# Attention inside a fused transformer layer: one wait for all of Q and K instead of a wait for each slice, and two deferred normalizations instead of three

## The chip, the cores and the metric

The kernel runs on the 8 cores of one Trainium2 chip. Each core computes one of 8 sequences, with all weights, and no core waits for another; they share the chip's memory. The metric is the device time of one execution in microseconds (us), set by the slowest core; the median over several executions is given. Engines in the profile: PE is TensorE's matmul, PEld its weight load, DVE is VectorE, ACT is ScalarE, POOL is GpSimd, SP is SyncE, which here only issues DMAs. Each engine takes its own instructions strictly in program order and meets the others through semaphores.

## What is computed

```python
xn   = layernorm(x)                              # x: 2048 x 1024 per core
q,k,v = split(xn @ w_in + b_in)                  # 16 heads of 64
S    = q k^T / 8 + alibi(head, key - query)      # causal
attn = softmax(S) v                              # per head
y = x + attn @ w_out + b_out + ffn(xn)           # ffn: ternary weights, int8 activations,
                                                 # silu(gate) * up, then down; inner width 4096
```

## The kernel before

Five stages follow each other: layer norm with activation quantization and V; attention; output projection; gate and up; down. The change touches attention only (`ph_attention`, from line 375), about 415 to 1320 us of the span.

Attention loops over 8 head pairs `hp`. A head pair starts with its **projections**: q and k of its two heads, transposed (128 rows, 64 per head; 2048 columns), in 8 groups of 8 matmuls (lines 448 and 452), one for each (q or k, 512 columns). A group accumulates in PSUM bank `qi % 4`, and ScalarE copies it out to SBUF in bfloat16 with the bias (line 462 for q, 466 for k). `qkv_order` sets the order of the groups, and `qk_ready` remembers each copy.

Then come the **score steps**, for two halves of the queries (`qh`). A block `j` is 512 queries; a step is a pair (j, ki), with a key tile `ki` of 128 keys. There are 9 to 28 steps in a half; early heads have short windows, so some steps have only the second head of the pair. In a step, for each head (`loc` 0 and 1):

- TensorE computes S (line 572) into bank 2, 3 or 4 for head 0, and 5, 6 or 7 for head 1, by step number modulo 3. Before it stand two waits: for the slices of q and k that it reads (`need`), and for the bank.
- ScalarE applies exp with the alibi bias (line 585); VectorE zeroes and masks at the diagonal (lines 595, 599).
- Two steps later TensorE multiplies with V (PV, line 502) into bank 0 (head 0) or bank 1 (head 1), both heads after a common wait. V has a column of ones, so row 64 is the softmax denominator.

When a block's last PV of a head is issued, `_norm_part1` puts ScalarE's copies of the denominator (line 523) and of the output (line 525) into the queue and VectorE's reciprocal of the 512 denominators (line 528). The rest, `part2`, is deferred in a first-in-first-out list, `norm_pending`: TensorE spreads the reciprocal over 64 rows (line 537, two passes in float32, into bank 4 for head 0 and bank 7 for head 1), VectorE multiplies (line 543), which frees the bank, and POOL stores the 64 x 512 result to memory (line 549). Two buffers `o_attn` (by j modulo 2) take the product; the multiply waits for the last store from the same buffer (`sa_guard`, semaphores SA0 and SA1). Four slots hold reciprocals, and ScalarE's denominator copy waits until the slot's last user, four items back, has been spread.

The list's length decides when an item is taken. At the start of a step one is taken if more than 3 are pending ("step place"). `_norm_part1` also takes one at first while more than 3 are pending ("forced place"). A block ends with head 0's item and then head 1's, so at each block's end one item is taken at the forced place, between the two heads' reciprocals, and one at the next step's start. In the last half, step places take whenever anything is pending.

Between the steps a generator (`pump`) quantizes the feed-forward weights: SP loads a tile, ScalarE sums magnitudes (line 702), later VectorE makes ternary values (lines 732 to 737), and POOL stores them.

Of the kernel before, what the change touches and what calls it, by code (L numbers as in the profile page):

```python
# [99 lines left out]
class Builder:  # L100
# [274 lines left out]
    def ph_attention(self):  # L375
        B = self
# [29 lines left out]
        norm_pending = []  # L406
        oun_next = [0]

        def emit_norm(maxn=1):
            for _ in range(maxn):  # L410
                if not norm_pending:
                    return
                norm_pending.pop(0)()
# [22 lines left out]
        for hp in range(8):  # L436
# [1 line left out]
            q_fm, k_fm = q_fm2[par], k_fm2[par]  # L438
            wq_cast = wq_cast_next
            B.waitg("tensor", [wq_cast[-1]])  # L440
            qk_ready = {}
            qkv_order = [(1, 0), (0, 0), (0, 1), (1, 1), (0, 2), (0, 3), (1, 2), (1, 3)]
            for qi, (qk, tc) in enumerate(qkv_order):
                    bank = qi % 4
                    Pb = B.P[bank]
                    B.waitg("tensor", B.bguard[bank])
                    for c in range(ND - 1):
                        B.em("tensor", lambda e, b=Pb, cc=c, q=qk, t=tc, p=par: e.matmul(  # L448
                            b[:], wqk[p][:, 1024 * q + 128 * cc:1024 * q + 128 * cc + 128],
                            xn_fm[cc][:, 512 * t:512 * t + 512],  # L450
                            start=(cc == 0), stop=False))
                    tg = B.op("tensor", lambda e, b=Pb, q=qk, t=tc, p=par: e.matmul(
                        b[:], wqk[p][:, 1024 * q + 128 * (ND - 1):1024 * q + 128 * ND],
                        xn_fm[ND - 1][:, 512 * t:512 * t + 512],
                        start=False, stop=True))
                    B.waitg("scalar", [tg])
                    B.waitg("scalar", qk_guard2[par])
                    qk_guard2[par] = []
                    dst = q_fm if qk == 0 else k_fm
                    bias = B.b_qk[:, 8 * qk + hp:8 * qk + hp + 1]  # L460
                    if qk == 0:
                        g = B.op("scalar", lambda e, b=Pb, t=tc, dd=dst, bi=bias: e.activation(
                            out=dd[:, 512 * t:512 * t + 512], in_=b[:], func=AF.Identity,
                            scale=B.cpool[:, 2:3], bias=bi))
                    else:
                        g = B.op("scalar", lambda e, b=Pb, t=tc, dd=dst, bi=bias: e.activation(
                            out=dd[:, 512 * t:512 * t + 512], in_=b[:], func=AF.Identity, bias=bi))
                    B.bguard[bank] = [g]
                    qk_ready[(qk, tc)] = g
            if hp < 7:  # L470
                wq_cast_next = load_wqk(hp + 1)
            if hp >= 2:
# [4 lines left out]
            for qh in range(2):  # L477
# [6 lines left out]
                def emit_v(si2, keys=keys, stepmap=stepmap, plans=plans, ready=ready, hp=hp, qh=qh):  # L484
                    sp2 = si2 % 3
                    infos = []
                    for loc2 in locs:
                        info = ready.pop((loc2, si2), None)
                        if info is None:
                            continue  # L490
                        ki2, j2, eg2, vg2, pbuf2, h2 = info
                        kivj = plans[loc2][1][j2]
                        first = (ki2 == kivj[0])
                        lastk = (ki2 == kivj[-1])
                        B.waitg("tensor", eg2)
                        B.waitg("tensor", vg2)
                        if first:
                            B.waitg("tensor", B.bguard[OBANK[loc2]])
                        infos.append((loc2, ki2, j2, pbuf2, h2, first, lastk))
                    for loc2, ki2, j2, pbuf2, h2, first, lastk in infos:  # L500
                        obank = OBANK[loc2]
                        g = B.op("tensor", lambda e, ob=B.P[obank], k=ki2, hh=h2, pb=pbuf2, f1=first, l1=lastk: e.matmul(  # L502
                            ob[0:65, :],
                            v_sb[:, 1040 * k + 65 * hh:1040 * k + 65 * hh + 65],
                            pb[:], start=f1, stop=l1))
                        pv_guard[loc2][sp2] = [g]
                        if lastk:
                            _norm_part1(loc2, j2, hp, qh, [g])

                def _norm_part1(loc2, j2, hp2, qh2, vlast):  # L510
                    while len(norm_pending) > 3:
                        emit_norm(1)
                    h2 = 2 * hp2 + loc2
                    jj = j2 % 2
                    obank = OBANK[loc2]
                    Ob = B.P[obank]
                    pu = oun_next[0]
                    oun_next[0] = (pu + 1) % 8
                    B.waitg("scalar", vlast)
                    B.waitg("scalar", oun_guard[pu])  # L520
                    ru = pu % 4
                    B.waitg("scalar", rr_guard[ru])
                    gs0 = B.op("scalar", lambda e, b=Ob, r2=ru: e.copy(  # L523
                        out=srow[0:1, 512 * r2:512 * r2 + 512], in_=b[64:65, :]))
                    gs_ = B.op("scalar", lambda e, b=Ob, p2=pu: e.copy(out=o_un[p2][0:64, :], in_=b[0:64, :]))
                    B.bguard[obank] = [gs_]
                    B.waitg("vector", [gs0])
                    gr = B.op("vector", lambda e, r2=ru: e.reciprocal(  # L528
                        out=B.r_row[0:1, 512 * r2:512 * r2 + 512],
                        in_=srow[0:1, 512 * r2:512 * r2 + 512]))  # L530

                    def part2(loc3=loc2, h3=h2, jj3=jj, qh3=qh2, pu3=pu, ru3=ru, gr3=gr, gs3=gs_):
                        rbank = SPOOL[loc3][2]
                        Rb = B.P[rbank]
                        B.waitg("tensor", [gr3])
                        B.waitg("tensor", B.bguard[rbank])
                        gt = B.op("tensor", lambda e, b=Rb, r2=ru3: e.matmul(  # L537
                            b[0:64, :], B.ones_row64[0:1, :],
                            B.r_row[0:1, 512 * r2:512 * r2 + 512], start=True, stop=True))
                        rr_guard[ru3] = [gt]  # L540
                        B.waitg("vector", [gt, gs3])
                        B.waitg("vector", sa_guard[jj3])
                        gv = B.op("vector", lambda e, b=Rb, p2=pu3, j2=jj3: e.tensor_tensor(  # L543
                            out=o_attn[0:64, 512 * j2:512 * j2 + 512],
                            in0=o_un[p2][0:64, :], in1=b[0:64, :], op=ALU.mult))
                        oun_guard[pu3] = [gv]
                        B.bguard[rbank] = [gv]
                        B.waitg("gpsimd", [gv])
                        sa_guard[jj3] = [B.dma("gpsimd",
                            B.s_attn[64 * h3:64 * h3 + 64, 1024 * qh3 + 512 * jj3:1024 * qh3 + 512 * jj3 + 512],  # L550
                            o_attn[0:64, 512 * jj3:512 * jj3 + 512], "SA%d" % jj3)]
                        B.store_done[h3] = B.store_done[h3] + sa_guard[jj3]
                    norm_pending.append(part2)

                final_blk = (hp == 7 and qh == 1)
                for si, (j, ki) in enumerate(keys):
                    sp = si % 3
                    if len(norm_pending) > (0 if final_blk else 3):
                        emit_norm(1)
                    for loc in locs:  # L560
                        st_ = stepmap[loc].get((j, ki))
# [3 lines left out]
                        sbank = SPOOL[loc][sp]  # L565
                        Sb = B.P[sbank]
                        wlo, whi = st_["wlo"], st_["whi"]
                        need = [qk_ready[(1, ki // 4)]]
                        need += [qk_ready[(0, tq)] for tq in range(wlo // 512, (whi - 1) // 512 + 1)]
                        B.waitg("tensor", need)  # L570
                        B.waitg("tensor", B.bguard[sbank])
                        tg = B.op("tensor", lambda e, b=Sb, l=loc, k=ki, a=wlo, z=whi, kf=k_fm, qf=q_fm: e.matmul(  # L572
                            b[0:128, 0:z - a],
# [419 lines left out]
```

How the kernel before makes its waits and increments, by code:

```python
    def wait(self, engine, sem, val):  # L172
        if val > 0:
            self.em(engine, lambda e, s=self._sem(sem), v=val: e.wait_ge(s, v))
# [8 lines left out]
    def dma(self, queue, out, in_, sem, transpose=False, slow=False, gate=()):  # L183
        sh = self._sem(sem)
        self.waitg(queue, gate)
        self.C[sem] += 16
        v = self.C[sem]
        if transpose:
            self.em(queue, lambda e, o=out, i=in_, s=sh: e.dma_start_transpose(out=o, in_=i).then_inc(s, 16))
        else:
            self.em(queue, lambda e, o=out, i=in_, s=sh, sl=slow: e.dma_start(out=o, in_=i, allow_slow_non_contiguous=sl).then_inc(s, 16))
        return (sem, v)
# [7 lines left out]
        def run(e, f=fn, sh=self.sem[s], p=prev, vv=v):  # L200
            if p > 0:
                e.wait_ge(sh, p)
            return f(e).then_inc(sh, 1)
```

## Time and profile before

| | us |
|---|---|
| median of 3 executions | 2294.19 |
| lowest and highest | 2291.85, 2301.63 |
| the profiled execution, its own time | 2291.89 |
| its span on the slowest core (core 5) | 2290.3 |
| shortest span of a core in it (core 4) | 2210.8 |
| PE busy in the span | 1448.5 (63%) |
| DVE busy | 1009.2 (44%) |
| ACT busy | 755.4 (33%) |

The span runs from the first to the last instruction of a core. In a row of the timeline the first number is the start in us from the span's start, the second the duration from the first to the last instruction that the row merges, then engine, line, operation, output and inputs, and how many (x2); in brackets stand the idle time of the engine before it and what released it. A name `pb` is a PSUM bank, `ba` and `fa` are the bfloat16 and float32 areas of SBUF.

### The profile page before, as it was taken

How to read it: one execution, taken by the hardware profiler on the slowest of the kernel's cores; microseconds unless marked ns; L12 is line 12 of the kernel's file. 1: busy time of each engine (PE TensorE's matmuls, PEld its weight loads, DVE VectorE, ACT ScalarE, POOL GpSimd, SP SyncE). 2: the span in 40 equal slices, each digit the busy share in tenths (PEclk: the TensorE clock that was granted, in tenths of full speed). 3: DMA queues.
4: the chain of work that ended last, by engine and by line, in shares of the span. 5: the costliest groups of instructions: out<-in, count | busy, mean ns of one | idle time of the engine just before them, and what ended most of it. 6: DMA issues, size and time to landing. Idle time of an engine off the chain costs nothing.

```text
span 2290.3 us, 23138 instructions; the slowest of 8 cores (2210.8 to 2290.3 us)
## 1 busy us (share of the span) xinstructions
PE 1448.5 (63%) x5304; PEld 511.7 (22%) x5304; DVE 1009.2 (44%) x1639; ACT 755.4 (33%) x1150; POOL 164.4 (7%) x276
## 2 busy tenths in 40 slices
PE   0003444466657576757567565348999999619998
PEld 0001111111112121212111111113444444304443
DVE  3006666465477763356764311004555555501110
ACT  0762222457644458765555600011222222000000
POOL 2000111100011110001110000000000000000000
PEclk9997677656656566667666777678999999859999
DMA  5764665333335554445530099992000110195761
GB/s 163 251 211 139 181 181 165 116 106 108 101 105 148 156 151 119 120 124 157 153 107 18 4 174 134 110 213 59 37 37 37 37 47 38 38 256 134 157 141 56
DMA packets 277126, 274.29 MB, mean 120 GB/s; under 512 B 208258, under 2 KB 224770, under 8 KB 276996
## 3 DMA queue, kind: packets, MB, share of 16 engines
q1 hardware_dynamic: 252164, 188.90, 36.7%
q0 software_dynamic: 20224, 67.12, 7.9%
q10 hardware_dynamic: 4608, 16.78, 3.5%
q8 instruction: 51, 0.84, 0.2%
q14 instruction: 79, 0.65, 0.1%
HBM read 155.32 MB, written 67.11 MB: 97 GB/s over the span
## 4 chain that ended last, share of the span: by engine, by line
PE 43%; DVE 22%; DMA 15%; ACT 8%; issue 7%; SPq 3%; DVEq 1%; POOL 0%; ACTq 0%; POOLq 0%
PE pb L922 9%; PE pb L833 9%; PE pb L811 8%; DMA s_acc<-fa 7%; DVE fa L528 7%; ACT ba L585 5%; PE pb L448 5%; PE pb L502 4%; DMA fa<-w_gate 3%; DVE ba L772 3%; PE pb L572 2%; SPq L189 2%; DVE ba L732 2%; DVE ba L734 2%; DVE ba L737 2%
## 5 line engine op out<-in xcount | busy, mean ns | idle before, releaser
L585 ACT ACTIVATE ba<-pb,fa 128x512 bf16<-128x512 f32 (+2 forms) x522 | 339.0, 649 | 205.4 <-PE pb L572 162.8
L502 PE MATMUL pb<-ba 128*65 128x512 bf16 x502 | 226.7, 544 | 161.9 <-DVE ba L599 119.4
L761 PE MATMUL pb<-ba 128*128 128x512 bf16 x256 | 91.6, 522 | 291.5 <-DVE ba L360 167.5
L922 PE MATMUL pb<-ba 128*128 128x512 bf16 x992 | 222.4, 383 | 68.0 <-DMA ba<-s_md 68.0
L528 DVE RECIPROCAL fa<-fa 1x512 f32<-1x512 f32 x64 | 213.8, 3341 | 49.8 <-ACT fa L523 44.4
L811 PE MATMUL pb<-ba 128*128 128x512 bf16 x896 | 215.9, 381 | 26.8 <-DVE fa L797 26.8
L833 PE MATMUL pb<-ba 128*128 128x512 bf16 x896 | 216.7, 382 | 16.7 <-DMA ba<-s_mu 16.7
L572 PE MATMUL pb<-ba 64*128 64x512 bf16 (+2 forms) x502 | 135.9, 492 | 125.8 <-DVE ba L543 125.0
L821 ACT ACTIVATE fa<-pb,fa 128x512 f32<-128x512 f32 x128 | 88.1, 688 | 357.5 <-PE pb L815 357.4
L843 DVE SCALAR_TENSOR_TENSOR fa<-pb,fa 128x512 f32<-128x512 f32 x128 | 96.1, 751 | 150.9 <-PE pb L837 150.2
L922 PEld LDWEIGHTS pb<-ba 128*128 128x128 bf16 x992 | 97.6, 99 | 187.8 <-issue 72.8
L933 DVE SCALAR_TENSOR_TENSOR fa<-pb,fa 128x512 f32<-128x512 f32 x32 | 24.0, 751 | 253.5 <-PE pb L926 253.5
L448 PE MATMUL pb<-ba 128*128 128x512 bf16 x448 | 124.5, 424 | 15.9 <-POOL ba L425 15.9
L662 PE MATMUL pb<-ba 128*128 128x512 bf16 x256 | 79.8, 467 | 85.2 <-DVE fa L671 72.4
L537 PE MATMUL pb<-fa 1*64 1x512 f32 x128 | 113.5, 1017 | 21.5 <-DVE fa L528 10.8
L811 PEld LDWEIGHTS pb<-ba 128*128 128x128 bf16 x896 | 87.8, 98 | 133.9 <-issue 29.3
L833 PEld LDWEIGHTS pb<-ba 128*128 128x128 bf16 x896 | 88.3, 99 | 124.4 <-issue 20.5
L702 ACT ACTIVATE ba<-fa 128x1024 bf16<-128x1024 f32 x96 | 101.4, 1056 | 30.6 <-DMA fa<-w_gate 20.2
L595 DVE MEMSET ba<- 128x128 bf16 (+2 forms) x247 | 60.6, 245 | 103.3 <-ACT ba L585 39.3
L761 PEld LDWEIGHTS pb<-ba 128*128 128x128 bf16 x256 | 28.7, 122 | 342.9 <-issue 334.4
L599 DVE TENSOR_TENSOR ba<-ba 128x128 bf16<-128x128 bf16 x256 | 57.8, 226 | 106.8 <-ACT ba L585 78.4
L502 PEld LDWEIGHTS pb<-ba 128*65 128x65 bf16 x502 | 43.8, 132 | 268.1 <-issue 268.1
(101 smaller groups left out, 1292.5 us busy)
## 6 DMA issues: line engine op xcount, KB each, us to landing
fa<-w_gate SPq DMA_DIRECT2D x64, 512.0 KB, 4.4
fa<-w_up SPq DMA_DIRECT2D x64, 512.0 KB, 3.9
fa<-w_down SPq DMA_DIRECT2D x64, 512.0 KB, 4.4
fa<-x SPq DMA_DIRECT2D x32, 512.0 KB, 5.7
s_n<-ba POOLq DMA_DIRECT2D x32, 512.0 KB, 2.9
fa<-w_in SPq DMA_DIRECT2D x24, 512.0 KB, 5.8
s_mg<-ba POOLq DMA_DIRECT2D x32, 256.0 KB, 4.6
s_mu<-ba POOLq DMA_DIRECT2D x32, 256.0 KB, 4.4
```

Source lines behind the costliest of these rows:

```text
L448: B.em("tensor", lambda e, b=Pb, cc=c, q=qk, t=tc, p=par: e.matmul(b[:], wqk[p][:, 1024 * q + 128 * cc:1024 * q + 128 * cc + 128], xn_fm[c ...
L502: g = B.op("tensor", lambda e, ob=B.P[obank], k=ki2, hh=h2, pb=pbuf2, f1=first, l1=lastk: e.matmul(ob[0:65, :], v_sb[:, 1040 * k + 65 * hh ...
L528: gr = B.op("vector", lambda e, r2=ru: e.reciprocal(out=B.r_row[0:1, 512 * r2:512 * r2 + 512], in_=srow[0:1, 512 * r2:512 * r2 + 512]))
L537: gt = B.op("tensor", lambda e, b=Rb, r2=ru3: e.matmul(b[0:64, :], B.ones_row64[0:1, :], B.r_row[0:1, 512 * r2:512 * r2 + 512], start=True ...
L572: tg = B.op("tensor", lambda e, b=Sb, l=loc, k=ki, a=wlo, z=whi, kf=k_fm, qf=q_fm: e.matmul(b[0:128, 0:z - a], kf[64 * l:64 * l + 64, 128 ...
L585: eg.append(B.op("scalar", lambda e, b=Sb, q=qg0, g0=gw, a=wlo, c=col, pb=pbuf, jj=j: e.activation(out=pb[:, q - 512 * jj:q - 512 * jj + g ...
L702: gv = B.op("scalar", lambda e, i=idx, c0=col: e.activation(out=sg[0], in_=wb[i], func=AF.Abs, accum_out=accs[:, c0:c0 + 1]))
L761: B.em("tensor", lambda e, b=Pb, cc=c, t=ts_, hh=half: e.matmul(b[:], xn_fm[cc][:, 128 * t:128 * t + 128], wv_sb[:, 1024 * cc + 512 * hh:1 ...
L811: B.em("tensor", lambda e, b=bg_, cc=c, tt=t, o=oc: e.matmul(b[:], n_fm[cc][:, 128 * tt:128 * tt + 128], mg[cc][:, 512 * o:512 * o + 512], ...
L833: B.em("tensor", lambda e, b=bu_, cc=c, tt=t, o=oc: e.matmul(b[:], n_fm[cc][:, 128 * tt:128 * tt + 128], mu[cc][:, 512 * o:512 * o + 512], ...
L843: gh = B.op("vector", lambda e, b=bu_, tt=t, o=oc, hs=h_sb: e.scalar_tensor_tensor(out=hs[:, 512 * o:512 * o + 512], in0=b[:], scalar=B.dq ...
L922: B.em("tensor", lambda e, b=Pb, cc=c, lt=tl, hh=half, nf=n2f: e.matmul(b[:], nf[cc][:, 128 * lt:128 * lt + 128], md[cc][:, 512 * hh:512 * ...
```

## The change

Four edits, all in `ph_attention`:

```diff
-            qk_ready = {}
-            qkv_order = [(1, 0), (0, 0), (0, 1), (1, 1), (0, 2), (0, 3), (1, 2), (1, 3)]
-            for qi, (qk, tc) in enumerate(qkv_order):
-                    bank = qi % 4
+            qk_ready = []
+            for qk in range(2):
+                for tc in range(4):
+                    bank = (qk * 4 + tc) % 4
...
-                    qk_ready[(qk, tc)] = g
+                    qk_ready.append(g)
+            B.waitg("tensor", [qk_ready[-1]])
             if hp < 7:
                 wq_cast_next = load_wqk(hp + 1)
...
                 def _norm_part1(loc2, j2, hp2, qh2, vlast):
-                    while len(norm_pending) > 3:
+                    while len(norm_pending) > 2:
                         emit_norm(1)
...
-                    if len(norm_pending) > (0 if final_blk else 3):
+                    if len(norm_pending) > (0 if final_blk else 2):
                         emit_norm(1)
...
                         wlo, whi = st_["wlo"], st_["whi"]
-                        need = [qk_ready[(1, ki // 4)]]
-                        need += [qk_ready[(0, tq)] for tq in range(wlo // 512, (whi - 1) // 512 + 1)]
-                        B.waitg("tensor", need)
                         B.waitg("tensor", B.bguard[sbank])
```

Q is now projected before K. TensorE waits once, after its last projection matmul, for the last of the 8 copies, and no longer before each S. The list keeps two items instead of three. No instruction of work is added or removed; in the changed file PV is line 503, the reciprocal 529, the spreading matmul 538, the multiply 544, S 570, exp 583, and the mask 597.

In the instruction order this shows as follows. SS, VS and TS are the semaphores that ScalarE, VectorE and TensorE count up; `pb4` is bank 4, which belongs to head 0, `pb7` to head 1. TensorE at the start of the last head pair, before:

```order
L452 MATMUL pb3<-ba 128x512
L537 MATMUL pb4<-fa 64x512 [waits VS,SS]
L572 MATMUL pb2<-ba 128x512 [waits SS]
L572 MATMUL pb5<-ba 128x512 [waits SS]
L572 MATMUL pb3<-ba 128x512 [waits SS]
L572 MATMUL pb6<-ba 128x512 [waits SS]
L572 MATMUL pb4<-ba 128x512 [waits SS,VS]
L572 MATMUL pb7<-ba 128x512 [waits SS,VS]
```

and with the change:

```order
L452 MATMUL pb3<-ba 128x512
L538 MATMUL pb7<-fa 64x512 [waits SS,VS]
L570 MATMUL pb2<-ba 128x512 [waits SS]
L570 MATMUL pb5<-ba 128x512 [waits SS]
L570 MATMUL pb3<-ba 128x512 [waits SS]
L570 MATMUL pb6<-ba 128x512 [waits SS]
L570 MATMUL pb4<-ba 128x512 [waits VS]
L570 MATMUL pb7<-ba 128x512 [waits VS]
```

The wait for the last copy (SS, now named first) stands ahead of the spreading matmul, and that one now writes bank 7. Seven head pairs, all but the first, start like this.

VectorE at the end of the first block of the last head pair, before:

```order
L599 TENSOR_TENSOR ba<-ba 128x128 [waits VS]
L528 RECIPROCAL fa<-fa 1x512 [waits SS,VS]
L543 TENSOR_TENSOR ba<-ba,pb7 64x512 [waits TS,SS,SA0,VS]
L528 RECIPROCAL fa<-fa 1x512 [waits SS,VS]
L543 TENSOR_TENSOR ba<-ba,pb4 64x512 [waits TS,SS,SA1,VS]
```

and with the change:

```order
L597 TENSOR_TENSOR ba<-ba 128x128 [waits VS]
L529 RECIPROCAL fa<-fa 1x512 [waits SS,VS]
L544 TENSOR_TENSOR ba<-ba,pb4 64x512 [waits TS,SS,SA1,VS]
L529 RECIPROCAL fa<-fa 1x512 [waits SS,VS]
L544 TENSOR_TENSOR ba<-ba,pb7 64x512 [waits TS,SS,SA1,VS]
```

The two multiplies keep their places, but the first now frees bank 4 and the second bank 7, where it was the other way round, and both wait for the same store semaphore. TensorE has its two spreading matmuls in the same exchange.

TensorE in the second half of the fifth head pair (`hp` 4), where four steps have only head 1, before:

```order
L537 MATMUL pb7<-fa 64x512 [waits VS,SS]
L537 MATMUL pb4<-fa 64x512 [waits VS,SS]
L572 MATMUL pb7<-ba 128x512 [waits SS,VS]
L502 MATMUL pb1<-ba 65x512 [waits SS]
L572 MATMUL pb5<-ba 128x512 [waits SS]
L502 MATMUL pb1<-ba 65x512 [waits SS]
L572 MATMUL pb3<-ba 128x512 [waits SS]
L572 MATMUL pb6<-ba 128x512 [waits SS]
L502 MATMUL pb1<-ba 65x512 [waits SS]
L572 MATMUL pb4<-ba 128x512 [waits SS,VS]
```

and with the change:

```order
L538 MATMUL pb4<-fa 64x512 [waits VS,SS]
L538 MATMUL pb7<-fa 64x512 [waits VS,SS]
L570 MATMUL pb7<-ba 128x512 [waits VS]
L503 MATMUL pb1<-ba 65x512 [waits SS]
L570 MATMUL pb5<-ba 128x512 [waits SS]
L503 MATMUL pb1<-ba 65x512 [waits SS]
L570 MATMUL pb3<-ba 128x512 [waits SS]
L570 MATMUL pb6<-ba 128x512 [waits SS]
L503 MATMUL pb1<-ba 65x512 [waits SS]
L570 MATMUL pb4<-ba 128x512 [waits VS]
```

The S that follows at once uses bank 7, which the first multiply freed and which now the second frees.

## Rows read from the trace of the kernel before

**Rows 1.** Spans and granted clock by core.

```profile
core 4: 2210.8 us, clock 0.788
core 5: 2290.3 us, clock 0.781
```

**Rows 2.** Stretches: width, busy (count) of PE, PEld, DVE, ACT, POOL, PEclk, DMA share, GB/s.

```profile
415.00:1320.00 905.00, 582.43 (x1651) 148.31 (x1652) 519.79 (x837) 534.68 (x843) 85.11 (x142) 0.65 0.38 111
1210.00:1212.00 2.00, 2.00 (x10) 0.50 (x8) 0.00 (x0) 0.69 (x1) 0.00 (x0) 1.00 0.06 12
1226.00:1231.00 5.00, 2.52 (x7) 0.39 (x5) 4.49 (x3) 2.75 (x4) 0.53 (x1) 0.50 0.05 13
```

**Rows 3.** Waits in the attention stage: us in total, times, longest us.

```profile
PE pb L572 <- DVE ba L543: 125.0, 31, 10.8
```

**Rows 4.** Timeline, end of the projections of the last head pair.

```profile
1210.34 0.38 PE L452 MATMUL pb<-ba 128*128 128x512 bf16 x1
1210.65 1.07 PE L537 MATMUL pb<-fa 1*64 1x512 f32 x2
1210.87 0.69 ACT L466 ACTIVATE ba<-pb,fa 128x512 bf16<-128x512 f32 x1 [1.04 <-PE pb L452]
1211.65 0.66 PE L572 MATMUL pb<-ba 64*128 64x512 bf16 x4
1212.24 9.27 ACT L585 ACTIVATE ba<-pb,fa 128x512 bf16<-128x512 f32 x12 [0.68 <-PE pb L572]
1212.86 0.60 PE L572 MATMUL pb<-ba 64*128 64x512 bf16 x2 [0.55 <-DVE ba L543]
```

**Rows 5.** Timeline, start of the first head pair.

```profile
433.16 1.28 ACT L585 ACT_TABLE_LOAD   x1
433.23 0.75 PE L572 MATMUL pb<-ba 64*128 64x256 bf16 x4 [0.77 <-ACT ba L466]
```

**Rows 6.** Timeline, a block's end in the last head pair.

```profile
1222.35 3.34 DVE L528 RECIPROCAL fa<-fa 1x512 f32<-1x512 f32 x1 [2.73 <-ACT fa L523]
1225.79 0.68 DVE L543 TENSOR_TENSOR ba<-ba,pb 64x512 bf16<-64x512 bf16 x1
1230.02 0.68 DVE L543 TENSOR_TENSOR ba<-ba,pb 64x512 bf16<-64x512 bf16 x1
1230.81 0.10 PEld L572 LDWEIGHTS pb<-ba 64*128 64x128 bf16 x1 [3.33 <-issue]
1230.84 0.84 PE L572 MATMUL pb<-ba 64*128 64x512 bf16 x2 [2.48 <-DVE ba L543]
1231.08 0.10 PEld L572 LDWEIGHTS pb<-ba 64*128 64x128 bf16 x1 [0.16 <-issue]
1233.42 4.59 ACT L585 ACTIVATE ba<-pb,fa 128x512 bf16<-128x512 f32 x6 [0.32 <-PE pb L572]
```

**Rows 7.** Timeline, the block's end in the fifth head pair's second half.

```profile
901.18 0.58 PE L572 MATMUL pb<-ba 64*128 64x512 bf16 x1 [3.14 <-DVE ba L543]
905.41 0.81 PE L572 MATMUL pb<-ba 64*128 64x512 bf16 x2 [0.86 <-DVE ba L543]
```

**Rows 8.** Timeline, first steps of the last half.

```profile
1251.75 1.46 DVE L543 TENSOR_TENSOR ba<-ba,pb 64x512 bf16<-64x512 bf16 x2 [2.64 <-DMA s_attn<-ba]
1253.36 0.81 PE L572 MATMUL pb<-ba 64*128 64x512 bf16 x2 [2.17 <-DVE ba L543]
1255.76 1.93 PE L537 MATMUL pb<-fa 1*64 1x512 f32 x2 [0.59 <-ACT ba L585]
```

**Rows 9.** Stores of attention outputs: all of core 5, then those in 865:869, 550:554.

```profile
DMA to landing us min/median/max: 1.9/2.1/9.9
...
DMA to landing us min/median/max: 4.0/4.0/4.0
...
DMA to landing us min/median/max: 3.4/3.4/3.4
```

**Rows 10.** Timeline, first wait for a multiply.

```profile
471.05 0.82 PE L572 MATMUL pb<-ba 64*128 64x256 bf16 x2 [5.75 <-DVE ba L543]
```

## The prediction, made before the changed kernel ran

> **What bounds the kernel now.** I read the cores first, then the attention stage as one stretch, then its waits, then the timeline at the places that the edits touch. The cores differ by 80 us [rows 1], but the code is the same on each and the edits stop at 1320 us, so what matters is how much later or earlier each core leaves attention. In that stage no engine is full: of 905 us PE is busy 582, ACT 535 and DVE 520 [rows 2]. It is a relay between the three, so a delay counts where the engine that is waited for is the last one in the relay. TensorE's idle time before S goes to one cause, the multiply on VectorE that frees bank 4 or 7: 125.0 us in 31 waits [rows 3]. The mechanism is in [rows 6]. At a block's end VectorE does reciprocal (3.34), multiply (0.68), reciprocal, multiply; the bank that the second multiply frees comes free at 1230.70, 8.35 us after the first reciprocal began, and S starts 0.14 later. After that stall the relay is led by TensorE for a while: ScalarE has a gap of 0.32 at 1233.42 while it waits for the next S. The 31 waits are 7 of the short kind after projections (0.55 [rows 4]), 19 block ends with both heads, and five odd ones: the very first block end [rows 10], two in the fifth head pair [rows 7], two in the last half (one in [rows 8]).
>
> **A. The wait for the last copy, at seven head pairs.** Now the spreading matmul starts at 1210.65, beside ScalarE's last copy (1210.87 to 1211.56), and S follows at 1211.65 [rows 4]. So S already comes just after the last copy, but by accident: the spreading matmul has filled that time. With the change the wait stands ahead of it. It can start 0.14 after the copy's end (the wake-up of [rows 6]), at 1211.70 instead of 1210.65, which is 1.05 later, and S 1.05 later as well. ScalarE is idle for S there and then has 12 exps in a row, 9.27 us [rows 4], so nothing behind absorbs it: 7 x 1.05 = +7.4. Bounds: 0, if the steps up to the block's end have slack that I don't see, and 7 x 2.0, if the matmul runs at its slow duration (below). Behind TensorE's wait stand the spreading matmul and all S; SP's and POOL's queues get no new wait. The later release of the multiply delays only head 1's S in the third step, while ScalarE has four exps (3.1 us) in hand. That K comes after Q in the projections changes nothing once all copies are awaited: 0.
>
> **B. The first head pair.** No item is pending there. S would start 1.05 later, at about 433.2, but ScalarE loads its exp table from 433.16 to 434.44 [rows 5], and the load hides S: 0. If the load itself stands behind the wait for S, +1.
>
> **C. The exchange of the banks at 19 block ends.** The same places take an item before and after, but a different one: with three kept it was head 1's item at the forced place and head 0's at the step place; with two it is the other way round. The chain of two reciprocals and two multiplies keeps its length and its start, ScalarE's first denominator copy. So TensorE still stands until the second multiply, but for head 1's S instead of head 0's; head 0's S has run some 4 us earlier. What is won on TensorE is the distance between the two S, from the weight load at 1230.81 to the one at 1231.08 [rows 6], 0.27. Head 0's exp (9.27/12 = 0.77) moves into ScalarE's idle time, but ScalarE then has its gap at 1233.42 anyway, so on the path I count nothing for it. Of 19 x 0.27 = 5.1 I take half, -2.5, since in the later blocks the weight quantization on VectorE also decides. Bounds 0 and -19.8 (rival 2).
>
> **D. The fifth head pair.** Its S at 901.18 is head 1's alone and uses bank 7, which the first multiply freed. It now waits for the second, as the S at 905.41 did [rows 7]. The light steps between them, 905.41 - 901.18 - 0.86 of waiting = 3.37 us, come after the stall instead of within it: +3.4 (bounds 0 and +4.2, the whole distance).
>
> **E. Two stores from one buffer in a row.** The two items taken at a block's end were of different blocks, so of different buffers (SA0, SA1). Now they are the two heads of one block: the second multiply also waits until the first one's store has landed. The multiplies are 1230.02 - 1226.47 = 3.55 us apart because of the reciprocal between them [rows 6]. Without it the last half shows the bare wait: 2.64 us for a store that lands in 1.9 [rows 8, 9]. So the new wait appears only where a store takes more than 1.9 + 0.91 = 2.8 us. The median is 2.1 [rows 9], which gives nothing; but at two block ends the store that is now waited for took 4.0 and 3.4 [rows 9], which would add 1.2 and 0.6. With one or two more like these I take +2; bounds 0 and 19 x 1.2 = +23. The Trainium skill (DMA: Bandwidth & Descriptors, Anatomy of one DMA — SWDGE (gpsimd) path) gives a fixed cost of about 2.0 us plus bytes over 436 GB/s, an estimate of 2.15 us for these 64 KB; by it the wait never appears and the sum would be 2 us lower. The trace agrees in the median, not in the two rows above.
>
> **F. The first block end.** One more item is taken there, so a second multiply stands between the reciprocals and the S that waits 5.75 [rows 10]: +0.8 (0.68 and the gap of 0.1). Bounds 0 and +2, a store at 4.0 as well.
>
> **G. The last half.** Four items were pending there, taken one a step, two of them from one buffer with no reciprocal between: that is the 2.64. With two kept, the first goes at the block's end before it, and only three are left for steps 0 to 2. S in the third step starts about when it did (1253.4), since the last multiply again waits for a store; but the spreading matmul that stood in the next step, 0.59 of idle and 1.93 [rows 8], is gone: -2.5 (bounds 0 and -4.7, with the stall of 2.17).
>
> **The removed waits.** 502 S lose one wait instruction. Between the two weight loads of [rows 6] lie two waits: 0.27 less the load's 0.10 leaves at most 0.085 for each. If TensorE's queue were late at each of them that would be 43 us, but its idle time before S is bank waits [rows 3], and most of the time matmuls still run while the waits are passed. I take 0.
>
> **Sum.** 7.4 + 0 - 2.5 + 3.4 + 2 + 0.8 - 2.5 = +8.6. The profiled execution took 2291.89, so 2300.5; the median of three was 2.3 higher, and I put the forecast between the two, at 2301.
>
> **The rivals.**
>
> 1. *The wait at the head pairs is absorbed.* For it: the stage has no full engine, and later steps wait on VectorE. Against it: twelve exps without a gap right behind it [rows 4]. Without A: 2301 - 7.4 = 2294.
> 2. *Head 0's early exp counts in full, and the change wins.* If ScalarE leads the relay from the stall on, each of 19 block ends gains 0.77 + 0.27: -19.8 instead of -2.5, so 2284. Against it: the gap of 0.32 just after the stall. For it: ScalarE then has six exps in a row [rows 6].
> 3. *The wait lowers TensorE's clock.* At 1210 to 1212 the granted clock is 1.00, 2.4 GHz, after eight dense groups; from 1226 to 1231, with TensorE waiting half the time, it is 0.50, 1.2 GHz [rows 2]. The spreading matmul takes 1.07 at the one and 1.93 at the other [rows 4, 8]. If the pause of a microsecond were enough, each head pair would lose 0.9 more: 7 x 0.9 = 6.3, so 2307. It decides if the clock falls before the first S. Against it: the pause is short beside those between 1226 and 1231. The Trainium skill (TensorE: Matmul & The Clock Gate, Part 1: The HAM clock gate) has the half clock as the default that activity lifts; by that rule alone a pause speaks against the change, and the two stretches agree with it as far as they go.
> 4. *Stores land late at most block ends, and the change is clearly slower.* The place is the second multiply of E, the price 1.2 at a landing of 4.0, and it decides from a landing of 2.8 on. With all 19 late, 2301 + 23 - 2 = 2322. For it: landings go up to 9.9. Against it: a median of 2.1 [rows 9].
>
> **How the numbers follow.** The forecast has a chance of 0.57, and 2293 to 2309 is its own range (E at 0, or D and A at their ends). Rival 1 has 0.17, rival 2 0.08, rival 3 0.10, rival 4 0.08. The range of 2285 to 2315 holds the forecast, rival 1, rival 3 and the edges of the others. What a measurement of this kernel can tell from no change is about 0.5%, 11.5 us: slower means above 2305.7, faster below 2282.7. Slower: rival 4, most of rival 3 and a tenth of the forecast, 0.08 + 0.08 + 0.07 = 0.23. Faster: most of rival 2, 0.06. The same: 0.71. One more doubt belongs to the range alone: the spread of 80 us between cores arises after attention [rows 1], and three executions lie 10 us apart.
>
> **What would show it.** A: at each of seven head pairs the spreading matmul starts some 0.1 after the last copy ends, and S 1.0 after that; a sequence as in [rows 4] would refute it. C: the waits for the multiply are about as many and as long, the first multiply of a pair is followed by one S, the second by one S; ScalarE's gap after the stall grows from 0.3 to about 1. D: one wait of about 7 us in place of 3.14 and 0.86. E: waits of the multiply for the store, few and under 1.5. G: no spreading matmul in the fourth step of the last half. The attention stage should end about 8.6 later than before on every core. The forecast is wrong if it ends less than 2 or more than 14 later, or if the time from there to the end changes by more than a few us.

## The result, and the profile after

| | before | after |
|---|---|---|
| median, 35 executions each | 2296.26 us | 2310.27 us |
| ratio of times, 95% interval | | 1.0057 (1.0037 to 1.0077) |
| attention stage, mean of 8 cores (range) | 904.8 (903.5 to 906.3) | 919.8 (918.6 to 921.6) |
| the same in a second profile | 906.0 (903.9 to 909.1) | 919.2 (916.8 to 922.9) |

The change makes the kernel 0.57% slower, 13 us of 2296, with an interval of 8.5 to 17.7. That lies in the forecast range of 2285 to 2315, just past the 0.5% that I had set as what can be told from no change; to that side I had given 0.23, and 0.71 to "the same". The attention stage, from its first projection matmul to its last spreading matmul, is read from the trace of each core. It is some 14 us longer on all eight, as much as the whole loss. It is also a far sharper measure than the time of the kernel, because the cores spread over 75 to 94 us only after attention, as before [rows 1]. The profiled execution after took 2327.54 us and was a disturbed one, so its span isn't compared, only its attention stage, which its undisturbed repetition confirms.

What the time behind the stage does, from the last spreading matmul to the end, the profiles don't settle. As a mean of 8 cores it was 920.8 and 923.7 us in the two profiles before and 943.7 and 938.6 in the two after, but between 920.5 and 935.8 in the variants below, whichever part of the change they have; and the runs were made on two chips, on which the kernel before itself took 2286 and some 2307 us. The ratio of the 35 executions, 13 us against 14 in the stage, leaves between -6 and +4 for it.

First the starts of the stage's first and last instructions in the profile after (slowest core; the two queries for lines 448 and 538):

```profile
L448 PE MATMUL pb<-ba x448: 379/379/634, 416.6 to 1225.6; 128*128 128x512 bf16 x150
...
L538 PE MATMUL pb<-fa x128: 587/1056/1112, 463.0 to 1334.7; 1*64 1x512 f32 x128
```

The stage runs from 416.6 to about 1335. Its waits (us in total, times, longest), where [rows 3] had 125.0 us in 31 waits:

```profile
PE pb L570 <- DVE ba L544: 122.9, 44, 8.8
...
PE pb L538 <- ACT ba L466: 8.4, 7, 1.2
...
DVE ba L544 <- DMA s_attn<-ba: 7.1, 4, 2.6
```

TensorE waits for the multiply as long as before, in more pieces. New are seven waits of 1.2 of the spreading matmul for the last copy, and three of the four multiplies that wait for a store; the fourth, of 2.6, is the last multiply of all, which waited as long before. The wait at the first block end, 0.9, the profile puts down to ScalarE; there too the store landed 0.16 before the multiply began. Timeline at the start of the last head pair, the place of [rows 4]:

```profile
1225.78 0.38 PE L452 MATMUL pb<-ba 128*128 128x512 bf16 x1
1226.32 0.69 ACT L466 ACTIVATE ba<-pb,fa 128x512 bf16<-128x512 f32 x1 [1.04 <-PE pb L452]
...
1227.36 1.11 PE L538 MATMUL pb<-fa 1*64 1x512 f32 x2 [1.20 <-ACT ba L466]
...
1228.41 1.46 PE L570 MATMUL pb<-ba 64*128 64x512 bf16 x5
...
1229.22 0.69 ACT L583 ACTIVATE ba<-pb,fa 128x512 bf16<-128x512 f32 x1 [2.21 <-PE pb L570]
```

The copy ends at 1227.01 and the spreading matmul starts at 1227.36. In [rows 4] it started 0.31 after the last projection matmul's start, here 1.58 after it. Start of the first head pair, as in [rows 5]:

```profile
432.96 0.89 PE L570 MATMUL pb<-ba 64*128 64x256 bf16 x6 [1.09 <-ACT ba L466]
...
433.37 1.28 ACT L583 ACT_TABLE_LOAD   x1 [0.65 <-PE pb L570]
```

The table load itself waits for S. The block's end of [rows 6]:

```profile
1243.57 3.34 DVE L529 RECIPROCAL fa<-fa 1x512 f32<-1x512 f32 x1
...
1244.51 0.60 PE L570 MATMUL pb<-ba 64*128 64x512 bf16 x1
1247.02 0.68 DVE L544 TENSOR_TENSOR ba<-ba,pb 64x512 bf16<-64x512 bf16 x1
...
1247.84 0.58 PE L570 MATMUL pb<-ba 64*128 64x512 bf16 x1 [2.73 <-DVE ba L544]
...
1248.63 0.69 ACT L583 ACTIVATE ba<-pb,fa 128x512 bf16<-128x512 f32 x1 [2.56 <-PE pb L570]
...
1249.35 0.61 PE L570 MATMUL pb<-ba 64*128 64x512 bf16 x2
...
1250.16 0.69 ACT L583 ACTIVATE ba<-pb,fa 128x512 bf16<-128x512 f32 x1 [0.84 <-PE pb L570]
```

Head 0's S runs early, head 1's waits for the second multiply; the next pair of S follows 1.51 after the stall (1249.35 less 1247.84). Before it took 1.77, from 1230.84 in [rows 6] to this row of the same timeline:

```profile
1232.61 0.61 PE L572 MATMUL pb<-ba 64*128 64x512 bf16 x2
```

ScalarE's gap has grown from 0.32 to 0.84. The fifth head pair, as in [rows 7]:

```profile
909.52 0.68 DVE L544 TENSOR_TENSOR ba<-ba,pb 64x512 bf16<-64x512 bf16 x1
...
913.75 0.68 DVE L544 TENSOR_TENSOR ba<-ba,pb 64x512 bf16<-64x512 bf16 x1
...
914.58 0.58 PE L570 MATMUL pb<-ba 64*128 64x512 bf16 x1 [7.39 <-DVE ba L544]
...
917.87 0.61 PE L570 MATMUL pb<-ba 64*128 64x512 bf16 x2
```

One wait of 7.39 stands in the place of 3.14 and 0.86. And a multiply that waits for its neighbour's store, in the sixth head pair:

```profile
1003.00 5.94 SPq L191 DMA_DIRECT2D fa<-w_down  x3
...
1003.31 0.68 DVE L544 TENSOR_TENSOR ba<-ba,pb 64x512 bf16<-64x512 bf16 x1
...
1004.09 3.34 DVE L529 RECIPROCAL fa<-fa 1x512 f32<-1x512 f32 x1
...
1004.52 0.53 POOL L191 DMA_DIRECT2D s_attn<-ba  x1 [14.88 <-DVE ba L544]
...
1008.99 0.68 DVE L544 TENSOR_TENSOR ba<-ba,pb 64x512 bf16<-64x512 bf16 x1 [1.56 <-DMA s_attn<-ba]
```

The store issued at 1004.52 lands 4.3 later, and the second multiply comes 1.56 after the reciprocal's end. The stores that are waited for, issued at 1004.5, 874.6, 555.6 and 468.2 us (output of the queries for the stores, one row each):

```profile
DMA to landing us min/median/max: 4.3/4.3/4.3
...
DMA to landing us min/median/max: 4.3/4.3/4.3
...
DMA to landing us min/median/max: 3.8/3.8/3.8
...
DMA to landing us min/median/max: 3.8/3.8/3.8
```

### The profile page after: what moved, and what is told of

The parts are those of the page before. It is cut to its first block, busy times and chain, and to the rows that moved or that the text cites. A ratio compares the mean times of both kernels' runs of the same rounds, so it can differ in the third digit from the quotient of the medians.

```text
span 2326.0 us, 22644 instructions; the slowest of 8 cores (2231.8 to 2326.0 us)
## 1 busy us (share of the span) xinstructions
PE 1463.8 (63%) x5304; PEld 512.5 (22%) x5304; DVE 1009.2 (43%) x1639; ACT 757.6 (33%) x1150; POOL 164.5 (7%) x276
## 4 chain that ended last, share of the span: by engine, by line
PE 42%; DVE 22%; DMA 15%; ACT 9%; issue 7%; SPq 2%; DVEq 1%; another core or an unknown queue 1%; POOL 0%; ACTq 0%; POOLq 0%
PE pb L920 9%; PE pb L831 8%; PE pb L809 8%; DMA s_acc<-fa 7%; DVE fa L529 6%; ACT ba L583 6%; PE pb L448 5%; PE pb L503 4%; DMA fa<-w_gate 3%; DVE ba L770 3%; SPq L189 2%; PE pb L570 2%; DVE ba L730 2%; DVE ba L732 2%; DVE ba L735 2%
## 5 line engine op out<-in xcount | busy, mean ns | idle before, releaser
L503 PE MATMUL pb<-ba 128*65 128x512 bf16 x502 | 232.8, 558 | 158.9 <-DVE ba L597 116.6
L570 PE MATMUL pb<-ba 64*128 64x512 bf16 (+2 forms) x502 | 145.6, 513 | 124.0 <-DVE ba L544 122.9
```

## The experiments

Each compares the length of the attention stage. Two controls come first, then one part of the change at a time. The last column gives the sum of the eight-matmul groups of the seven later projections, because the same matmuls differ there from profile to profile (below).

| kernel | attention, mean (range) | against 905.4 | seven projections |
|---|---|---|---|
| before, two profiles | 904.8, 906.0 | | 112.1, 113.0 |
| changed, two profiles | 919.8, 919.2 | +14.1 | 112.9, 112.2 |
| wait only | 913.0 (910.6 to 916.5) | +7.6 | 111.3 |
| two kept only | 909.1 (905.9 to 911.1) | +3.7 | 111.6 |
| changed, wait behind the spreading matmul | 911.3 (908.9 to 914.0) | +5.9 | 112.4 |
| changed, four buffers | 914.1 (909.1 to 918.9) | +8.7 | 111.5 |
| changed, banks swapped | 916.6 (914.7 to 919.0) | +11.2 | 112.5 |
| before, items taken in mid-block | 875.1 (869.3 to 888.3) | -30.3 | 113.4 |

**Control: the kernel before again.** No edit.

> The kernel before, once more, as a control for the length of the attention stage (first projection matmul to last spreading matmul, mean over the 8 cores). It was 904.9 us in the first profile, 903.5 to 906.3 by core. If the stage repeats, it is 904 to 906 again and differences of 1 us between kernels can be read from one profile each; if it drifts by several us, they can't.

906.0 against 904.8: the stage repeats to about 1 us, a little less well than expected, so parts of 1 us can't be told from one profile by its length alone.

**Control: the changed kernel again.** No edit.

> The changed kernel once more, as a control. Attention took 919.8 us in its first profile, against 904.8 and 906.0 of the kernel before. If the parts add up (wait only +7.6, two kept +3.7, and the length of the projection groups, which differs by up to 1.7 us in sum between profiles), it is 917 to 920. Rival (the two parts interact and cost 3 us more together): again 919 or more with projection groups no longer than in the other profiles.

919.2, with projections of ordinary length (112.2). By its words this fits the rival too, so the run alone doesn't decide; the sum of the parts does. Wait only and two kept only give +7.6 and +3.7, and their projections are 1.2 and 0.9 shorter than the mean of the four profiles of the two kernels (112.5), so +8.8 and +4.6 on equal terms: 13.4 together against 14.1. That leaves 0.7 to an interaction, less than the stage repeats to, and not the rival's 3.

**Wait only.** The list stays at three.

```diff
-                    while len(norm_pending) > 2:
+                    while len(norm_pending) > 3:
...
-                    if len(norm_pending) > (0 if final_blk else 2):
+                    if len(norm_pending) > (0 if final_blk else 3):
```

> The change with the list still at three items: Q before K, one wait for the last copy ahead of the spreading matmul, no wait before each S. Theory (the two parts of the change add up; the wait costs 1.24 at each of seven head pairs and some 0.4 at the first): attention 904.9 + 9 = 914. Rival (the wait interacts with the exchanged items and costs little alone): under 909. Rival (the missing waits before S save TensorE's time): under 909 as well, but with S 1.2 later at each head pair.

+7.6, or +8.8 with projections of equal length: the theory. Both rivals, under 909, fall. Start of its last head pair (timeline, core 3):

```profile
1221.33 0.38 PE L452 MATMUL pb<-ba 128*128 128x512 bf16 x1
1221.87 0.69 ACT L466 ACTIVATE ba<-pb,fa 128x512 bf16<-128x512 f32 x1 [1.04 <-PE pb L452]
...
1222.91 1.04 PE L538 MATMUL pb<-fa 1*64 1x512 f32 x2 [1.20 <-ACT ba L466]
...
1223.88 0.61 PE L570 MATMUL pb<-ba 64*128 64x512 bf16 x4
```

S comes 2.17 after the last projection matmul's end (1221.33 + 0.38), where it came 0.93 after it: 1.24 lost at each of seven places, on every core.

**Two kept only.** The kernel before with the two thresholds of the list at 2.

> The kernel before with the list at two items, nothing else. Theory: the sum of fifth head pair (+3.7), stores from one buffer (+3.5), first block end (+1.3), last half (-2.9) and earlier S of head 0 (-2.9) is about +3, and with e1 it makes the change's +15 only if some 3 us come from both together: attention 908. Rival (the exchange is the main cost): 911 or more, and e1 is then near 909.

909.1, against an expected 908; the rival, 911 or more, falls, and the 3 us that were to come from both parts together aren't there. Set beside the control step by step (mean of 8 cores), S falls behind by 1.7 after the first block end, by 1.0, 0.9 and 1.3 at the third step of a half in the second, fifth and sixth head pair, and by 4.3 in the fifth's second half; it gains 2.7 in the last half.

**The wait moved behind the spreading matmul.** On the changed kernel:

```diff
-            B.waitg("tensor", [qk_ready[-1]])
...
                         emit_norm(1)
+                    if qh == 0 and si == 0:
+                        B.waitg("tensor", [qk_ready[-1]])
                     for loc in locs:
```

> The changed kernel with the single wait for the last copy moved behind the first step's spreading matmul, ahead of the first S. Theory (the cost of the wait is the spreading matmul that it holds up, not the waiting for K and Q as such): S starts about 0.9 to 1.0 after the last projection matmul again, and attention falls from 919.8 to about 911. Rival (waiting for all copies costs wherever it stands): it stays above 917.

911.3, 8.2 less than the changed kernel: nearly all of what the wait cost at the seven later head pairs. The rival, above 917, falls. Timeline (core 3):

```profile
1218.23 0.38 PE L452 MATMUL pb<-ba 128*128 128x512 bf16 x1
...
1218.54 1.07 PE L537 MATMUL pb<-fa 1*64 1x512 f32 x2
1218.77 0.69 ACT L466 ACTIVATE ba<-pb,fa 128x512 bf16<-128x512 f32 x1 [1.04 <-PE pb L452]
...
1219.70 1.42 PE L571 MATMUL pb<-ba 64*128 64x512 bf16 x6
```

The spreading matmul fills the time of the copy again, and S follows the copy's end (1219.46) by 0.24. So waiting for all of Q and K costs 0.16 at a head pair (S 1.09 after the last matmul, not 0.93); the rest is the order of two lines. It also bears on the removed waits before each S. This kernel has none of them and, against two kept only, is 2.2 longer, which 0.16 seven times, some 0.4 in the first head pair and 0.8 of projections account for. They were worth nothing that can be seen beside the 1 us to which the stage repeats.

**Four product buffers.** On the changed kernel:

```diff
-        o_attn = ba.alloc(1024)
+        o_attn = ba.alloc(2048)
-        sa_guard = [[], []]
+        sa_guard = [[], [], [], []]
-                    jj = j2 % 2
+                    jj = 2 * (j2 % 2) + loc2
```

and the store's column from `jj3 // 2`.

> The changed kernel with four product buffers and four store semaphores, one for each head and block parity, so that the two multiplies of a block's end never share a buffer. Theory (term E is the wait for the first head's store at a few block ends): attention falls by 3 to 4 us, and the three jumps of about 1 us that the changed kernel has at the third step of a half (second, fifth, sixth head pair) are gone. Rival (those jumps are something else, as VectorE's queue): no change.

-5.4, more than the 3 to 4 expected, with 1.0 of it from shorter projections. The rival falls: the jumps are gone, and most of a fourth that I had put down to the first block end, where S falls behind by 0.8 in place of 2.0. Step by step (mean of 8 cores) these four places give back 1.2 to 1.7 each, 5.4 together. Two more differences nearly cancel: the first stall of the last half gets 1.3 shorter, where the kernel before also waited for a store (2.64 in [rows 8]), and in the seventh head pair S falls 1.4 further behind, which isn't explained. The multiply's own idle times, by what ended them (query for line 544, core 3), have no store among them any more:

```profile
  PE pb L570: 48.1, 6
  PE pb L538: 27.4, 5
  ACT ba L583: 0.5, 1
```

**Banks swapped.** On the changed kernel:

```diff
-                        rbank = SPOOL[loc3][2]
+                        rbank = SPOOL[1 - loc3][2]
```

> The changed kernel with head 0's item spread into bank 7 and head 1's into bank 4, so that the multiplies free the banks in the order of the kernel before while all else stays. Theory (terms C and D are the order in which the banks come free): the 4.3 us of the fifth head pair's second half go away, the 19 block ends give back 1 to 5 us, so attention falls by 0 to 3 us; S of head 0 at the third step waits for the second multiply again. Rival (the fifth head pair's loss has another cause): it stays at +4.3 there.

-2.9. At the fifth head pair the jump of 4.2 is gone, and its S waits for the first multiply (timeline, core 3):

```profile
910.60 0.68 DVE L544 TENSOR_TENSOR ba<-ba,pb 64x512 bf16<-64x512 bf16 x1
...
911.43 0.58 PE L570 MATMUL pb<-ba 64*128 64x512 bf16 x1 [3.14 <-DVE ba L544]
```

The waits of the whole stage are back to what [rows 3] showed:

```profile
PE pb L570 <- DVE ba L544: 126.6, 31, 10.5
```

The rival falls. The remaining 4.2 - 2.9 = 1.3 is what the early S of head 0 had gained at all other places together. That is the difference of two means, about as large as the 1 us to which the stage repeats, and step by step it holds +0.9 in the seventh head pair and -0.8 in the last half that aren't explained; so its size is soft. Its sign fits the 0.26 that the timeline shows at a single stall.

**Items taken in mid-block.** The stall itself, 125 us in both kernels, was still there to be tested. On the kernel before, with the four buffers:

```diff
-                    if len(norm_pending) > (0 if final_blk else 3):
-                        emit_norm(1)
+                    step_no[0] += 1
+                    if norm_pending and si % 3 == 1 and step_no[0] - born[0] >= 5:
+                        emit_norm(2)
```

`born` keeps the step at which each pending item was put in.

> The kernel before with items no longer taken at block ends: a step whose number modulo 3 is 1 takes up to two, once the oldest is at least 5 steps old (four product buffers; more than three pending still forces one). Theory (the 125 us that TensorE idles before S come from multiplies that stand in VectorE's queue behind reciprocals just issued): most block-end stalls go, S never waits 4 us or more for a multiply, and attention falls by 50 to 90 us to 815 to 855, the kernel by 2 to 4%. Rival (VectorE's reciprocals themselves hold up masks or exps, so the stall only moves): attention falls by less than 20 us.

875.1, 30 us less, the only version here whose stage is shorter than that of the kernel before. The kernel's time against the kernel before has the ratio 0.985 (0.977 to 0.993). Two cores hold the mean up: cores 0 and 1 took 880.6 and 888.3 us, with a granted clock of 0.81 in a projection of core 1 (523 to 533 us) where [rows 2] show 1.00, and the six others average 872.0. What the four buffers alone give to the kernel before was not tried. The expectation of 50 to 90 was too high and "never 4 us or more" was wrong. Waits in the stage (core 4):

```profile
PE pb L505 <- DVE ba L604: 87.0, 67, 5.0
...
PE pb L577 <- DVE ba L546: 66.6, 35, 10.0
...
PE pb L505 <- ACT ba L528: 49.9, 16, 4.2
```

S still waits 66.6 us for multiplies. Part of the rest now shows as PV waiting for ScalarE's copies of the output, 49.9 us, against 3.8 us before. The rival, a gain under 20, falls too: the truth lies between the two.

## Why the prediction was right or wrong

| term | forecast | measured | from |
|---|---|---|---|
| A, wait ahead of the spreading matmul | +7.4 | +8.7 | 7 x 1.24, on all cores |
| B, first head pair | 0 | +0.4 | table load behind S |
| C, head 0's S early | -2.5 | -1.3 | banks swapped |
| D, fifth head pair | +3.4 | +4.2 | banks swapped |
| E, two stores from one buffer | +2 | +5.1 | four store waits of the changed kernel |
| F, first block end | +0.8 | +0.8 | four buffers, what is left there |
| G, last half | -2.5 | -2.7 | two kept only |
| sum | +8.6 | +15.2 | |
| the stage itself | | +14.1 | two profiles of each |

The direction was right, and the mechanisms too: the measured parts add up to the whole within the 1 us or so to which the stage repeats. The sum was too small by 5.5 us (the median came out 9 above the forecast of 2301, 4 of them because the forecast stood on 2292 and the median before is 2296), and with it the chance for slower: a sum of 14 would have called for more than half on that side.

**E was the mis-sized term, and half of the error.** The step that failed is "with one or two more like these I take +2". I had the right threshold, 2.8 us, and had read from [rows 9] that the stores at two such block ends were slow; but I took their durations before as what they would be after, and didn't look up the two others. The trace of the kernel before has them, at 470:474 and 989:993:

```profile
DMA to landing us min/median/max: 4.1/4.1/4.1
...
DMA to landing us min/median/max: 3.3/3.3/3.3
```

With all four the term would have been 3.6. With the change the store that is waited for lands in 3.8 to 4.3 at four block ends, the first one included, where the multiplies stand 4.5 to 5.0 apart and not 3.55: 0.9 to 1.5 each, 5.1 in sum. Four buffers gave back 5.4 at these four places, so the term is about 5. They are all at the end of a head pair's first half, where SP is fetching weight tiles at the same time (the row at 1003.00 of the timeline after has three loads). The core's DMA moves 150 to 200 GB/s in the 8 us around each of the four, and 21 GB/s from 1243 to 1250, where the store of the block's end lands in 1.9; that this traffic is what slows the stores was not tried. The bound of +23 held, the value did not. By the Trainium skill's fixed cost of about 2.0 us plus bytes over 436 GB/s (DMA: Bandwidth & Descriptors, Anatomy of one DMA — SWDGE (gpsimd) path) such a store takes 2.15 us, an estimate, and the term is zero. The trace disagrees here: four landings of 3.8 to 4.3 decided.

**A was short by a wake-up.** I took 0.14 from a wait for one semaphore. The spreading matmul's wait is 0.35 after the copy's end (1227.36 less 1227.01): after the wait that is released last, two more stand in TensorE's queue before its weight load, for the reciprocal and the bank. Those two add 0.21, some 0.1 each, where I had taken at most 0.085 for a wait. Before, they were passed while the last projection matmul ran. In the experiment with the wait moved behind, S follows the copy by 0.24.

**B.** I had named the possibility that the load stands behind the wait for S, and put 0 as the value. It does, and S comes some 0.4 to 0.6 later up to the first block end.

**D.** The whole distance between the two multiplies was lost, the end of my bound (4.2), and not 3.4: the 0.86 that S had waited at its second stall went with the stall, but the light steps did not catch it up. Why the step-by-step lag came down from 4.2 to 3.3 at step 17 and rose back to 4.2 by step 21 isn't settled; ScalarE working without gaps there would do it.

**C** was smaller than half of 19 x 0.27. The gain at the one stall shown is there to the hundredth, 0.26 where I had 0.27, and ScalarE's exp behind its gap comes as much earlier after the stalled S; what becomes of it further on isn't shown.

**The rivals.** Rival 1, the wait absorbed, falls: wait only is +7.6. Rival 2, the early exp in full, falls: C is -1.3. Rival 3, a lower clock after the pause, falls: the spreading matmul takes 1.11 at 1227.36 and 1.04 in the experiment, near the 1.07 of [rows 4] and not 1.93. The granted clock stays near 1.00 there and is 0.50 at the block's end (stretches of the profile after, columns as in [rows 2]):

```profile
1226.00:1228.40 2.40, 1.20 (x3) 0.19 (x2) 0.00 (x0) 0.69 (x1) 0.00 (x0) 0.96 0.01 3
1244.00:1248.00 4.00, 1.27 (x4) 0.20 (x2) 3.79 (x3) 1.88 (x3) 0.53 (x1) 0.50 0.07 16
```

Rival 4 was right in its place and its price a block end, but at 4 block ends and not at 19. Its landings of up to 9.9 were misread: the first line of [rows 9] takes in the eight loads by SP that read the results back, and the 9.9 is one of them. The 64 stores alone land in 1.9 to 7.0, median 2.0.

**What was to show it.** Seven waits of 1.2, one wait of 7.39, a few store waits of 0.9 to 1.5, a gap of 0.84 on ScalarE and no spreading matmul in the last half's fourth step came as said. The waits for the multiply last as long as before but are 44, not about 31. The stage was to end 8.6 later, and the forecast called wrong if it was over 14: it came out on that line, at 14.1. It was also called wrong if the time behind the stage changed by more than a few us, and that is open, as said with the result.

## What to carry to other kernels

Where a wait stands in an in-order queue can cost more than what it waits for: moving one wait behind an independent matmul gave back 8 of 9 us here. When deferred work is regrouped, list for each item which buffer and bank its new neighbour uses. Here the same places in the queue, with the items shifted by one, put two stores on one buffer and freed the wrong bank first. And a stall that both versions share may be the larger prize: taking the items away from the reciprocals was worth, together with the four buffers that it needs, twice as much as the whole change cost.

## What the runs showed of the hardware that I had not expected

The eight groups of projection matmuls of a head pair, 64 equal matmuls, took from 14.9 to 16.9 us, with no wait in them, on all cores and in all kernels but the last, where cores 0 and 1 took up to 18.3 and 19.1. The timeline of the kernel before shows where it comes from, at the first projection (core 5):

```profile
415.57 3.15 PE L448 MATMUL pb<-ba 128*128 128x512 bf16 x7 [15.87 <-POOL ba L425]
...
418.94 2.73 PE L448 MATMUL pb<-ba 128*128 128x512 bf16 x7
...
421.72 1.67 PE L448 MATMUL pb<-ba 128*128 128x512 bf16 x7
```

The matmuls follow each other 0.43 us apart at first and then 0.22: the granted clock is 0.50, the half clock, from 415.6 to 418.9 and 1.00, the full one, from 421.8 to 431.8. Every such stretch of the seven later head pairs starts at the half clock and changes in the first or second group, after 6 to 14 matmuls, and that place moves from one time to the next. Over seven head pairs this is 111.3 to 113.0 us by profile (without the last kernel), which is most of what keeps the stage from repeating better than to 1 us.

A 64 KB store's time to land depends on when it is issued: a median of 2.0 us over the 64 stores of the kernel before, 3.8 to 4.3 at the four places of term E after, and up to 7.0.
